# Weight transfers of a two-layer attention and expert kernel eight chunks ahead from the head, and a fused form of the clipped experts

## The chip, the cores and the metric

The kernel runs on all 8 cores of one Trainium2 chip. Each core takes 2 of 16 sequences and computes them alone; no core waits for another. The time is that of the slowest core, in microseconds (us), the median of several runs. In the profile the engines are PE (TensorE's matmuls; PEld is its weight load), DVE (VectorE), ACT (ScalarE), POOL (GpSimd) and SP (SyncE, which only issues transfers here).

## The reference

Each sequence has 128 tokens of 256 channels, x, and a context of the same size. Four blocks follow one another, all in float32:

1. an attention of x on the context over channels, 8 heads (`a`, layer 0), added to x with a factor gamma;
2. 16 clipped experts, 4 chosen for each token (`b`): with g and u the gate and up projections plus biases, `g = min(g, 7)`, `u = clip(u, -7, 7)`, `h = (u + 1) * g * sigmoid(1.702 g)`, then the down projection, weighted by the router's softmax over the chosen four, and a down bias;
3. an attention in which each of 8 groups attends to the tokens and to the context (`c`, with 8-bit rounding of the tokens and of the outputs), and a causal attention with rotary positions (`d`, 4 groups);
4. 8 experts of twice the width, 2 chosen for each token (`e`), `h = silu(x w1) * (x w3)`.

## The kernel before

**Weights in chunks.** Every product with weights is made of bfloat16 parts: the upper part of a weight (rounded) and the lower one (the weight minus its upper part). All weights are cut into 60 chunks in the order of use: 0 to 15 for `b` (1,536 columns), 16 to 19 (`x`, 1,024) for the keys and values of the context, 20 to 35 for `c` (1,280), 36 to 43 for `d` (in turn 1,536 and 1,024), 44 to 59 for `e` (1,536). A ring of 16 slots in SBUF holds both parts. The class `Weights` makes a chunk in three steps:

- `load`: a transfer issued by GpSimd writes the upper part, rounding on the way;
- `negate`: ScalarE writes minus the upper part into the place of the lower one, and raises `negated`;
- `lower`: a second transfer issued by GpSimd adds the float32 weights to it, which leaves the lower part.

`load(n)` waits until the slot's old chunk is used and until chunk n-4 is negated; `lower(n)` waits until chunk n is negated and the lower part of n-4 has landed. `fetch(n)` is `lower(n)` and then `load(n + 4)`. In every stage GpSimd issues `fetch(FIRST + u + 4)` in step u and ScalarE negates chunk `FIRST + u + 5`, so a lower part is issued four steps before its use, an upper one eight, and a negation stands one step ahead of the transfer that needs it. The first upper part is loaded in the second half of `a`.

**Order of the work.** Each engine has one program in order, written by `ticks`: in tick t it runs the pieces (lag, f) as f(t - lag), in the order of the list. A piece begins with its waits, and what stands behind it on that engine waits too. In `b` the pieces of an expert u are: `project` (24 matmuls of 256 columns, TensorE), `clip` (VectorE: gate bias and upper limit, L717), `gates` (ScalarE, Sigmoid, L543), `up` (ScalarE, bias, L530), `clip_up` (VectorE, both limits, L724), `glu` (GpSimd, gate times sigmoid, L493), `gated` (VectorE, L730), `first_part` (ScalarE, L553) and `second_part` (GpSimd, L498), which split h in two bfloat16 parts, `down` (12 matmuls, two steps later) and `add` (VectorE, L756). In `e` they are `project`, `gates` (L545), `swiglu` (VectorE, L738), `first_part`, `second_part`, `down` (one step later) and `add`.

**Seam between `b` and `c`.** `ContextHeads` projects the context (8 fills, L795). ScalarE evacuates fills 0 to 4 and negates one chunk behind each of the first four; only then does it write the normed tokens for `c` (`m_gate`, L991), from which VectorE's rounding and the first projection of `c` follow.

**Causal attention.** In `d` GpSimd runs in each step `fetch`, and then the rotation of the queries and of the key (L1181), for which TensorE's turn of that step (L1252) waits. ScalarE's list is concat, value, evac_qk, evac_prob, negate, exps.

**Small parameters.** SyncE issues 26 transfers in all, the two outputs included: x, context, and then 18 small tables (L89), all on one semaphore, for which VectorE waits in step 3's `update` of `a` (L323).

## Time and profile before

| what | us |
|---|---|
| median of 3 runs (lowest, highest) | 422.51 (421.24, 424.08) |
| the profiled execution, its own time | 420.56 |
| its span on the slowest core (core 7) | 418.8 |
| spans of the other cores | 411.7 to 415.7 |
| `a`, first layer's attention | 0 to 50 |
| `b`, clipped experts: projections | 57 to 131 |
| seam, then `c`, `d`, `e` | 131 to 157, to 272, to 338, to the end |
| GpSimd's wait for the variance ahead of `d`, of `e` | 8.9, 15.6 |
| GpSimd's waits for the rotary products in `d`, 7 in all | 20.7 |
| VectorE's waits for the Silu in `e`, 16 in all | 49.1 |

Transfers by chunk, KB in each of the two parts, and median us from issue to landing of upper and lower part: `b` 384 (14.0, 14.7), `x` 256 (16.7, 12.1), `c` 320 (10.4, 6.5), `d` 384 (7.7, 6.8) and 256 (6.2, 5.6), `e` 384 (8.4, 10.3).

A line of the timeline gives the start and the length in us, engine, line of the code, operation, tile written and tile read with their shapes, the count of instructions merged, and in brackets how long the engine had been idle and what ended that. A line of windows gives the length of a stretch, the busy time of each engine in it with the count of instructions, TensorE's granted clock as a share of full speed, the mean busy share of the 16 DMA engines and what they moved.

### The profile page before, as it was taken

To read this page: it belongs to the slowest core of one execution; us is meant where nothing else is said; L and a number is where in the kernel's file an instruction comes from. 1 tells how busy PE (TensorE), PEld (TensorE's weight loads), DVE (VectorE), ACT (ScalarE), POOL (GpSimd) and SP (SyncE) were. 2 spreads that over 40 slices of the span, in tenths; PEclk is the share of its full clock that TensorE was granted. 3 is DMA by queue.
4 is the path that set the end of the run, shared out by engine and by line. 5 is a ranking of instruction groups with operands and counts; after the bars stand their busy time and mean duration, and the time that the engine had idled before them with its cause. 6 is when DMAs were issued, how large, how long until landed. Compare 5 with 4: busy or idle time off the path is not lost.

```text
span 418.8 us, 7974 instructions; the slowest of 8 cores (411.7 to 418.8 us)
## 1 busy us (share of the span) xinstructions
PE 359.1 (86%) x2720; PEld 277.3 (66%) x2720; DVE 263.1 (63%) x804; ACT 273.6 (65%) x626; POOL 225.9 (54%) x280
## 2 busy tenths in 40 slices
PE   7899789987799917688999997788999879998795
PEld 3566358776677405677888886536767558887683
DVE  5574246887888347779999999865647362232222
ACT  3667647877666585799999997227767526665431
POOL 4747727887697622476657664156354024664322
PEclk9999969999999976999999999999999989999997
DMA  3007999999999896868887874029988024999920
GB/s 86 13 3 101 143 155 157 154 161 153 158 157 159 110 147 96 117 82 120 123 104 108 125 106 72 1 31 149 134 119 130 19 24 73 156 156 159 151 40 26
DMA packets 20952, 44.81 MB, mean 107 GB/s; under 512 B 4384, under 2 KB 5424, under 8 KB 20912
## 3 DMA queue, kind: packets, MB, share of 16 engines
q0 software_dynamic: 17280, 43.00, 71.7%
q1 hardware_dynamic: 3632, 1.31, 1.4%
q8 instruction: 22, 0.36, 0.4%
q14 instruction: 18, 0.15, 0.1%
HBM read 87.03 MB, written 0.26 MB: 208 GB/s over the span
## 4 chain that ended last, share of the span: by engine, by line
PE 24%; DVE 21%; issue 17%; POOL 15%; DMA 14%; ACT 6%; SPq 0%; POOLq 0%; DVEq 0%; ACTq 0%
POOL ca_rstd L1173 5%; DMA w_lower<-in_e_w 4%; DVE ca_nq L1430 4%; PE ps L590 4%; DMA w_lower<-in_b_w 4%; DMA w_upper<-in_e_w 3%; DVE ca_stats L1404 3%; POOL w_lower L195 3%; PE ps L1239 3%; PE ps L1260 3%; PE ps L370 3%; DVE m_hid L724 2%; POOL m_hT L498 2%; DMA w_upper<-in_b_w 2%; PE ps L392 2%
## 5 line engine op out<-in xcount | busy, mean ns | idle before, releaser
L184 ACT ACTIVATE w_lower<-w_upper 128x1536 bf16<-128x1536 bf16 (+2 forms) x60 | 82.4, 1373 | 23.9 <-DMA w_upper<-in_b_w 9.9
L590 PE MATMUL ps<-m_XT,w_upper 128*128 128x256 bf16 x512 | 89.1, 280 | 10.3 <-DMA w_lower<-in_b_w 6.7
L590 PE MATMUL ps<-m_XT,w_lower 128*128 128x256 bf16 x256 | 71.4, 279 | 0.0
L590 PEld LDWEIGHTS ps<-m_XT,w_upper 128*128 128x128 bf16 x512 | 50.2, 100 | 21.1 <-DMA w_lower<-in_b_w 9.4
L498 POOL TENSOR_TENSOR m_hT<-m_hid,m_hT 128x512 bf16<-128x512 f32 x32 | 39.3, 1228 | 30.2 <-ACT m_hT L553 30.0
L627 PE MATMUL ps<-w_upper,m_hT 128*128 128x256 bf16 x256 | 44.3, 275 | 4.2 <-POOL m_hT L498 4.0
L738 DVE TENSOR_TENSOR m_hid<-ps,m_sig 128x512 f32<-128x512 f32 x16 | 11.1, 691 | 49.1 <-ACT m_sig L545 49.1
L1239 PE MATMUL ps<-w_upper,ct_xs 128*128 128x256 bf16 (+1 forms) x256 | 36.3, 258 | 2.3 <-DVE ct_xs L1018 2.3
L553 ACT ACTIVATE m_hT<-m_hid 128x512 bf16<-128x512 f32 x32 | 20.1, 629 | 24.0 <-DVE m_hid L738 12.2
L627 PE MATMUL ps<-w_lower,m_hT 128*128 128x256 bf16 x128 | 35.2, 275 | 0.0
L1153 POOL TENSOR_TENSOR ca_prob<-ca_prob,ca_rsum 128x512 f32<-128x512 f32 x16 | 16.8, 1050 | 32.9 <-DVE ca_rsum L1462 32.9
L1173 POOL TENSOR_TENSOR ca_rstd<-ca_var,half 128x6 f32<-128x6 f32 x16 | 22.0, 1376 | 21.2 <-DVE ca_var L1422 21.2
L724 DVE TENSOR_SCALAR m_hid<-m_hid 128x512 f32<-128x512 f32 x16 | 25.2, 1578 | 12.5 <-ACT m_hid L530 12.5
L627 PEld LDWEIGHTS ps<-w_upper,m_hT 128*128 128x128 bf16 x256 | 24.5, 98 | 9.8 <-POOL m_hT L498 7.0
L1239 PE MATMUL ps<-w_lower,ct_xs 128*128 128x256 bf16 (+1 forms) x128 | 29.8, 257 | 0.0
L1361 ACT ACTIVATE ca_qk<-ps,cs_hw 128x256 f32<-128x256 f32 (+1 forms) x64 | 27.8, 540 | 2.5 <-PE ps L1252 2.5
L590 PEld LDWEIGHTS ps<-m_XT,w_lower 128*128 128x128 bf16 x256 | 25.7, 100 | 3.5
L1239 PEld LDWEIGHTS ps<-w_upper,ct_xs 128*128 128x128 bf16 x256 | 23.8, 102 | 6.1 <-DVE ct_xs L1018 1.9
L493 POOL TENSOR_TENSOR m_sig<-m_gate,m_sig 128x512 f32<-128x512 f32 x16 | 22.5, 1409 | 7.8 <-ACT m_sig L543 7.8
L1350 ACT ACTIVATE ca_prob<-ps,ca_nmax 128x128 f32<-128x128 f32 x64 | 22.9, 380 | 5.6 <-DVE ca_nmax L1455 5.1
L1181 POOL TENSOR_TENSOR da_nq<-da_ra,da_rb 128x512 f32<-128x512 f32 (+1 forms) x16 | 13.9, 893 | 20.7 <-DVE da_rb L1446 20.7
L271 POOL TENSOR_TENSOR a_prob<-a_prob,a_rsum 128x512 f32<-128x512 f32 x16 | 17.2, 1076 | 11.5 <-DVE a_rsum L312 11.5
(233 smaller groups left out, 955.2 us busy)
## 6 DMA issues: line engine op xcount, KB each, us to landing
w_upper<-in_b_w POOLq DMA_DIRECT2D x16, 384.0 KB, 14.0
w_lower<-in_b_w POOLq DMA_DIRECT2D x16, 384.0 KB, 14.7
w_upper<-in_e_w POOLq DMA_DIRECT2D x16, 384.0 KB, 8.4
w_lower<-in_e_w POOLq DMA_DIRECT2D x16, 384.0 KB, 10.3
w_upper<-in_c_w POOLq DMA_DIRECT2D x16, 320.0 KB, 10.4
w_lower<-in_c_w POOLq DMA_DIRECT2D x16, 320.0 KB, 6.5
w_upper<-in_d_w POOLq DMA_DIRECT2D x4, 384.0 KB, 7.7
w_lower<-in_d_w POOLq DMA_DIRECT2D x4, 384.0 KB, 6.8
```

The costliest lines, as they stand in the source:

```text
L184: act.activation(self.parts[1][:, s, cols], self.parts[0][:, s, cols], ACT.Copy, scale=-1.0).then_inc(self.negated, 1)
L271: pool.tensor_tensor(prob[:, s], prob[:, s], rsum[:, s, :, None].to_broadcast([P, DC, D]), ALU.mult).then_inc(prob_ok, 1)
L493: pool.tensor_tensor(sig[:, s, :], gate[:, s, :], sig[:, s, :], ALU.mult).then_inc(glu_ok, 1)
L498: pool.tensor_tensor(hT[:, s, 1].rearrange("p f t -> p (f t)"), hid[:, s, :], hT[:, s, 0].rearrange("p f t -> p (f t)"), ALU.subtract).the ...
L553: act.activation(hT[:, s, 0].rearrange("p f t -> p (f t)"), hid[:, s, :], ACT.Copy).then_inc(h_hi, 1)
L590: mm = pe.matmul(GU[:, 2 * (u % 2) + half, blocks(f)], w.part(a, FIRST + u, at, at + P), XT[:, b, ch, :], start=(ch == 0 and (a, b) == PRO ...
L627: mm = pe.matmul(OUT[:, e % 2 * B + t, 0:D], hT[:, u % 2, b, f, t * P:(t + 1) * P], w.part(a, FIRST + u, at, at + D), start=(part == 0 and ...
L724: dve.tensor_scalar(hid[:, s, :], hid[:, s, :], 7.0, -7.0, ALU.min, ALU.max).then_inc(clip_ok, 1)
L1173: pool.tensor_tensor(rstd[:, p, :], var[:, p, :], k.half[:, 0:NH], ALU.pow).then_inc(rstd_ok, 1)
L1239: mm = pe.matmul(QKV[:, bank, lo * P:hi * P], tokens(which, xpart, ch, b), weights, start=(ch == 0 and (wpart, xpart) == PRODUCTS[0]), sto ...
L1350: ins = act.activation(prob[:, p, h, :], S[:, h * P:(h + 1) * P], ACT.Exp, bias=nmax[:, p, h:h + 1], scale=-1.0, accum_out=sums[:, p, h:h ...
L1361: ins = act.activation(qk[:, p, a:b, :].rearrange("p h d -> p (h d)"), TQ[:, a // 4, a % 4 * P:(a % 4 + b - a) * P], ACT.Identity, bias=hw ...
```

## The change

Transfers. Four uppers are loaded at the head, behind the first root; in `a` a pair (lower n, upper n + 4) is issued every second step, and VectorE makes the negations 0 to 8 there (`negate_on_vector`). In `b` and in the seam all runs eight chunks ahead instead of four. In `c`, `d` and `e` three tables say in which step GpSimd issues which chunk and ScalarE negates which (step -1 stands ahead of the norm).

Clipped experts. silu(1.702 g) is 1.702 g sigmoid(1.702 g), so the router's weights are divided by 1.702 (`share`). VectorE adds a bias already raised by one and takes the limit of 8 straight from PSUM (`clip_up`), and the lower limit, -6, is taken with the product (`gated`). ScalarE's `up` and GpSimd's `glu` go.

```diff
-    AHEAD = 4
     LEAD = 4
+    BEFORE = 8
+    LOADS = {
+        "c": {**{u: [32 + u] for u in range(4)}, **{u: [27 + u] for u in range(9, 16)}},
+        "d": {-1: [43, 44], 0: [45, 46], 1: [47], 2: [48, 49], 3: [50], 4: [51], 5: [52], 6: [53], 7: [54]},
+        "e": {-1: [55, 56], 0: [57], 1: [58], 2: [59]},
+    }
+    LOWERS = {
+        "c": {**{u: [28 + u] for u in range(8)}, 13: [36], 14: [37], 15: [38]},
+        "d": {-1: [39, 40], 0: [41, 42], 1: [43], 2: [44, 45], 3: [46], 4: [47], 5: [48], 6: [49], 7: [50]},
+        "e": {-1: [51, 52], **{u: [53 + u] for u in range(7)}},
+    }
+    NEGATES = {
+        "c": {**{u: [29 + u] for u in range(7)}, 11: [36], 12: [37], 13: [38], 14: [39], 15: [40]},
+        "d": {0: [41, 42], 1: [43, 44], 2: [45], 3: [46, 47], 4: [48], 5: [49], 6: [50], 7: [51]},
+        "e": {-1: [52], **{u: [53 + u] for u in range(7)}},
+    }
...
+    def negate_on_vector(self, dve, n):
+        s, cols = self.cols(n)
+        dve.wait_ge(self.upper_in[n % self.RING], 16 * (n // self.RING + 1))
+        dve.tensor_scalar(self.parts[1][:, s, cols], self.parts[0][:, s, cols], -1.0, None,
+                          ALU.mult).then_inc(self.negated, 1)
...
+    def planned(self, pool, tag, u):
+
+        for n in self.LOWERS[tag].get(u, ()):
+            self.lower(pool, n)
+        for n in self.LOADS[tag].get(u, ()):
+            self.load(pool, n)
+
+    def negate_planned(self, act, tag, u):
+        for n in self.NEGATES[tag].get(u, ()):
+            self.negate(act, n)
...
         root(0)
+        for n in range(w.LEAD):
+            w.load(pool, n)
...
         def fetch(u):
-            w.fetch(pool, u - (STEPS - w.AHEAD))
+            if u % 2 == 0:
+                w.fetch(pool, u // 2)
...
-        ticks(STEPS, [(-1, measure), (-1, query), (0, minimum), (1, reciprocal), (1, cross_scales), (5, update)])
+        def negate(u):
+            if u % 2 == 0:
+                w.negate_on_vector(dve, u // 2)
+        ticks(STEPS, [(-1, measure), (-1, query), (0, minimum), (1, reciprocal), (1, cross_scales), (3, negate),
+                      (5, update)])
+        w.negate_on_vector(dve, w.BEFORE)
...
-        def negate(u):
-            w.negate(act, u - (STEPS - w.AHEAD - 1))
-        ticks(STEPS, [(1, exps), (3, evacuate), (3, negate)])
+        ticks(STEPS, [(1, exps), (3, evacuate)])
...
         def fetch(u):
-            w.fetch(pool, FIRST + u + w.AHEAD)
-        ticks(STEPS, [(0, fetch), (1, second_part), (0, glu)] if m.clipped else [(0, fetch), (0, second_part)])
+            if m.clipped:
+                w.fetch(pool, w.BEFORE + u)
+            else:
+                w.planned(pool, tag, u)
+        ticks(STEPS, [(0, fetch), (1, second_part)] if m.clipped else [(0, fetch), (0, second_part)])
...
-                ins = act.activation(sig[:, s, :], gate[:, s, :], ACT.Sigmoid, scale=1.702)
+                ins = act.activation(sig[:, s, :], gate[:, s, :], ACT.Silu, scale=ALPHA)
...
-        ticks(STEPS, [(1, first_part), (0, gates), (0, up), (0, negate)] if m.clipped
+        ticks(STEPS, [(1, first_part), (0, gates), (0, negate)] if m.clipped
               else [(0, gates), (0, first_part), (0, negate)])
...
         def clip_up(u):
             s = u % 2
-            dve.wait_ge(up_ok, u + 1)
-            dve.tensor_scalar(hid[:, s, :], hid[:, s, :], 7.0, -7.0, ALU.min, ALU.max).then_inc(clip_ok, 1)
+            if u >= 2:
+                dve.wait_ge(h_lo, u - 1)
+            for f in range(FC):
+                ins = dve.tensor_scalar(hid[:, s, blocks(f)], GU[:, 2 * s + 1, blocks(f)], up_bias[:, u, f:f + 1],
+                                        LIMIT + 1.0, ALU.add, ALU.min)
+            ins.then_inc(up_ok, 1)
...
-            ticks(STEPS, [(0, clip), (1, bias_add), (LAG + 1, add), (0, clip_up), (0, gated)])
+            ticks(STEPS, [(0, clip), (0, clip_up), (1, bias_add), (LAG + 1, add), (0, gated)])
...
                 if f < self.CHUNKS:
-                    w.negate(act, FIRST + f + w.AHEAD + 1)
+                    w.negate(act, FIRST + f + w.BEFORE + 1)
```

## Rows read from the trace of the kernel before

**Rows 1.** Windows by stage: experts `b`, seam, cross-attention.
```profile
57.00:131.00 74.00, 65.77 (x553) 54.28 (x551) 58.11 (x99) 50.39 (x78) 55.36 (x58) 0.96 1.06 157
131.00:157.00 26.00, 15.73 (x86) 7.90 (x84) 12.81 (x30) 17.86 (x30) 12.73 (x17) 0.89 0.95 135
157.00:272.00 115.00, 99.28 (x863) 86.56 (x864) 102.62 (x441) 93.04 (x261) 59.93 (x62) 0.97 0.68 96
```
**Rows 2.** The page's DMA queues: packets, MB, share of 16 engines over the span.
```profile
q0 software_dynamic: 17280, 43.00, 71.7%
q1 hardware_dynamic: 3632, 1.31, 1.4%
```
**Rows 3.** Source line 176, the upper loads: first and last start, issue to landing.
```profile
L176 POOL DMA_DIRECT2D w_upper<-in_b_w x16: 573/830/1195, 32.4 to 93.3; - x16
...
DMA to landing us min/median/max: 4.5/10.1/18.6
```
**Rows 4.** Timeline of the seam between the clipped experts and cross-attention.
```profile
142.33 0.77 PE L906 MATMUL ps<-ident,m_norm 128*128 128x128 f32 x4 [0.91 <-DVE m_norm L857]
...
148.52 1.27 ACT L184 ACTIVATE w_lower<-w_upper 128x1280 bf16<-128x1280 bf16 x1 [2.91 <-DMA w_upper<-in_c_w]
...
150.17 3.75 ACT L991 ACTIVATE m_gate<-ps,cs_norm 128x256 bf16<-128x256 f32 x8
```
**Rows 5.** Timeline of ScalarE in the last expert stage: three of its gates.
```profile
374.63 0.60 ACT L545 ACTIVATE m_sig<-ps 128x512 f32<-128x512 f32 x1 [0.57 <-PE ps L590]
...
378.56 0.60 ACT L545 ACTIVATE m_sig<-ps 128x512 f32<-128x512 f32 x1
...
398.36 0.60 ACT L545 ACTIVATE m_sig<-ps 128x512 f32<-128x512 f32 x1 [2.57 <-PE ps L590]
```
**Rows 6.** Timeline of the head: first root, last small load, first update.
```profile
4.00 0.57 POOL L256 TENSOR_TENSOR a_rstd<-a_rstd,half 128x1 f32<-128x1 f32 x1
...
11.57 0.42 SPq L89 DMA_DIRECT2D s_b_db<-in_b_db  x1
...
23.74 0.46 DVE L323 SCALAR_TENSOR_TENSOR x<-ps,s_gamma,x 64x256 f32<-64x256 f32 x1
```
**Rows 7.** Timeline of the first attention's end: ScalarE's last negation, TensorE's last matmuls.
```profile
47.06 1.48 ACT L184 ACTIVATE w_lower<-w_upper 128x1536 bf16<-128x1536 bf16 x1 [0.69 <-DMA w_upper<-in_b_w]
...
49.08 1.05 PE L392 MATMUL ps<-a_probT,a_vT 128*32 128x256 f32 x4 [1.61 <-ACT a_probT L350]
```
**Rows 8.** Timeline of VectorE: gate clips of experts 2 and 15, a bfloat16 operation.
```profile
71.33 0.87 DVE L717 TENSOR_SCALAR m_gate<-ps,s_b_bias 128x256 f32<-128x256 f32 x2
...
131.16 0.87 DVE L717 TENSOR_SCALAR m_gate<-ps,s_b_bias 128x256 f32<-128x256 f32 x2
...
152.13 0.43 DVE L920 TENSOR_SCALAR m_gate<-m_gate 128x1024 bf16<-128x1024 bf16 x1 [9.53 <-ACT m_gate L991]
```
**Rows 9.** Timeline of GpSimd: a lower and an upper issued back to back.
```profile
351.22 0.89 POOL L195 DMA_DIRECT2D w_lower<-in_e_w  x1 [0.44 <-ACT w_lower L184]
351.82 0.84 POOL L176 DMA_DIRECT2D w_upper<-in_e_w  x1
```
**Rows 10.** Timeline of causal attention's first steps: negation, turns, rotations of step 1.
```profile
280.33 1.05 ACT L184 ACTIVATE w_lower<-w_upper 128x1024 bf16<-128x1024 bf16 x1
...
282.96 0.71 PE L1252 MATMUL ps<-ident,da_nq 128*128 128x128 f32 x5
...
283.94 1.75 POOL L1181 TENSOR_TENSOR da_nq<-da_ra,da_rb 128x512 f32<-128x512 f32 x2
...
287.85 0.71 PE L1252 MATMUL ps<-ident,da_nq 128*128 128x128 f32 x5
```
**Rows 11.** Timeline of the last expert stage's step 0: gates, negation, second part.
```profile
347.49 0.60 ACT L545 ACTIVATE m_sig<-ps 128x512 f32<-128x512 f32 x1 [1.41 <-PE ps L590]
...
349.45 1.47 ACT L184 ACTIVATE w_lower<-w_upper 128x1536 bf16<-128x1536 bf16 x1
...
349.63 1.15 POOL L498 TENSOR_TENSOR m_hT<-m_hid,m_hT 128x512 bf16<-128x512 f32 x1 [7.64 <-ACT m_hT L553]
```

More of the change, by code:

```diff
@@ L167, in load @@
     def load(self, pool, n):
-        if not 0 <= n < len(self.chunks):
-            return
         r, (s, cols) = n % self.RING, self.cols(n)
@@ L176, in load @@
         pool.dma_start(self.parts[0][:, s, cols], self.chunks[n]).then_inc(self.upper_in[r], 16)
+    def negate_on_vector(self, dve, n):
[3 more added lines that the diff above has]
+                          ALU.mult).then_inc(self.negated, 1)
     def negate(self, act, n):
-        if not 0 <= n < len(self.chunks):
-            return
         s, cols = self.cols(n)
+        if n == self.BEFORE + 1:
+            act.wait_ge(self.negated, n)
         act.wait_ge(self.upper_in[n % self.RING], 16 * (n // self.RING + 1))
@@ L187, in lower @@
     def lower(self, pool, n):
-        if not 0 <= n < len(self.chunks):
-            return
         r, (s, cols) = n % self.RING, self.cols(n)
@@ L462, in moe @@
         wT = sb("wT", [P, T])
-        (zeroed, route_ok, wt_turned, wt_ok, bias_ok, bias_used, gate_ok, up_ok, clip_ok, glu_ok) = k.sems(tag, (
-            "zeroed route_ok wt_turned wt_ok bias_ok bias_used gate_ok up_ok clip_ok glu_ok"))
+        up_bias = sb("up_bias", [P, E, FC])
+        share = sb("share", [P, B, E])
+        (zeroed, route_ok, wt_turned, wt_ok, bias_ok, bias_used, gate_ok, up_ok, share_ok) = k.sems(tag, (
+            "zeroed route_ok wt_turned wt_ok bias_ok bias_used gate_ok up_ok share_ok"))
+    else:
+        share = route
     if out is not None:
@@ L488, in _ @@
             pool.memset(wT[:], 0.0).then_inc(zeroed, 1)
-        def glu(u):
-            s = u % 2
-            pool.wait_ge(sig_ok, u + 1)
-            pool.tensor_tensor(sig[:, s, :], gate[:, s, :], sig[:, s, :], ALU.mult).then_inc(glu_ok, 1)
         def second_part(u):
@@ L516, in _ @@
         act.activation(route[:], route[:], ACT.Exp).then_inc(exp_ok, 1)
-        act.activation(warm[:], k.half[:, 0:1], ACT.Sigmoid if m.clipped else ACT.Silu)
+        act.activation(warm[:], k.half[:, 0:1], ACT.Silu)
         if m.clipped:
@@ L664, in _ @@
             moments(g)
+        if m.clipped:
+            dve.tensor_scalar(up_bias[:], bias[:, :, 1, :], 1.0, None, ALU.add).then_inc(share_ok, 1)
         for g in range(B):
@@ L706, in _ @@
             last.then_inc(route_ok, 1)
+            dve.wait_ge(route_ok, 1)
+            dve.tensor_scalar(share[:], route[:], 1.0 / ALPHA, None, ALU.mult).then_inc(share_ok, 1)
         else:
@@ L722, in clip_up @@
             s = u % 2
-            dve.wait_ge(up_ok, u + 1)
-            dve.tensor_scalar(hid[:, s, :], hid[:, s, :], 7.0, -7.0, ALU.min, ALU.max).then_inc(clip_ok, 1)
+            if u >= 2:
[4 more added lines that the diff above has]
+            ins.then_inc(up_ok, 1)
         def gated(u):
             s = u % 2
-            dve.wait_ge(clip_ok, u + 1)
-            dve.wait_ge(glu_ok, u + 1)
-            dve.scalar_tensor_tensor(out=hid[:, s, :], in0=hid[:, s, :], scalar=1.0, in1=sig[:, s, :],
-                                     op0=ALU.add, op1=ALU.mult).then_inc(h_ok, 1)
+            dve.wait_ge(up_ok, u + 1)
+            dve.wait_ge(sig_ok, u + 1)
+            dve.scalar_tensor_tensor(out=hid[:, s, :], in0=hid[:, s, :], scalar=1.0 - LIMIT, in1=sig[:, s, :],
+                                     op0=ALU.max, op1=ALU.mult).then_inc(h_ok, 1)
         def swiglu(u):
@@ L752, in add @@
             dve.wait_ge(w.used, FIRST + u + 1)
+            if m.clipped and u == 0:
+                dve.wait_ge(share_ok, 2)
             if e:
@@ L834, in fetch, with double_norm @@
     def fetch(self, pool, i):
-        self.w.fetch(pool, self.FIRST + i + self.w.AHEAD)
-def double_norm(k: Kernel, tag, first, second, scope, src_ok, heads=None):
+        self.w.fetch(pool, self.FIRST + i + self.w.BEFORE)
+def double_norm(k: Kernel, w: Weights, tag, first, second, scope, src_ok, heads=None):
     x, ident, ps, block = k.x, k.ident, k.ps, k.block
@@ L1040, in __init__ @@
         fin_ok, hi_ok, self.lo_ok = k.sems("dt", "fin_ok hi_ok lo_ok")
-        TP, turned, first_norm = double_norm(k, "d", *norms, scope, src_ok)
+        TP, turned, first_norm = double_norm(k, w, "d", *norms, scope, src_ok)
         cols = lambda g: slice(g * P, (g + 1) * P)
```

35 lines of the change are left out of this document (19 added, 16 removed).

## The prediction

> **What bounds the kernel now.** I read the windows by stage first, then the chain of waits, then the timeline engine by engine at each seam. The kernel has no single bound. The first expert stage (57 to 131 us) and the seam behind it (131 to 157) have the DMA engines busy all the time [rows 1], at 157 and 135 GB/s; the weight queue carries 43.0 of the 44.3 MB [rows 2]. But nothing of it runs before 32.4 us, when the first weight chunk is issued [rows 3]. In the seam ScalarE negates chunk after chunk in program order; it has waited 2.91 us for an upper half at 148.52, and only at 150.17 does it reach the tokens of the cross-attention, whose turns began at 142.33 [rows 4]. Cross-attention is paced by VectorE (102.6 of 115 us busy) [rows 1] and causal attention by TensorE. In the last expert stage a step takes 3.93 us (374.63 to 378.56) until uppers come late: 378.56 to 398.36, four intervals, take 19.8 us where the pace makes 15.7 [rows 5].
>
> **Part 1: transfers from the head.** Before the seam ends, ScalarE must have negated upper 24 now, and upper 28 after the change, behind lower 24: 29 uppers and 25 lowers, at the sizes of the table (16 chunks of 384 KB, 4 of 256, the rest 320) 18,816 KB, 19.3 MB. At 157 GB/s [rows 1] that is 123 us. The first upper is issued behind the root at 4.6 us [rows 6]; the shortest time from issue to landing is 4.5 us [rows 3], 2.5 of it data at that rate, so data start near 6.5; the small parameters take about 2 us of engine time (1.4% of the span is 5.9 us for all of queue 1, of which this is the later part) [rows 2]. The queue never runs dry: a pair (786 kB, 5.0 us) is issued every second step of the first attention, 4.96 us. So upper 28 lands at 8 + 123 + 1 = 132, and negation (1.3) and one evacuation (0.5) bring the tokens' start to **134 us, where it was 150.2: 16 us less**.
>
> The compute path must not be later. The first attention ends at 50.1 now; ScalarE's four negations, 1.5 us each, stand in its last steps, the last waiting 0.69 us for its upper and holding up the final evacuation by which TensorE waits 1.61 us [rows 7]. Without them I put the last matmul near 45.9. VectorE makes eight negations instead: 0.43 us for 1,024 elements [rows 8] makes about 0.65 for 1,536, in ticks where it idles over 1 us. GpSimd issues a pair per two ticks; lower and upper take 0.60 + 0.84 us [rows 9], 0.3 us more than it has free ahead of the next scaling, eight times: 2 us back. Net 2 us earlier. In the expert stage a step takes (131.16 - 71.33)/13 = 4.60 us [rows 8], TensorE needs 3.93 [rows 5]. The new vector work (0.87 gate, 0.87 up, 0.87 add, 0.7 product, from the gate's row [rows 8], the product by size) is 3.3 us and no longer stands between two ScalarE and one GpSimd operations, so TensorE sets the step: 13 x 0.67 = 8.7 us. The last clip of the gate then starts at 131.2 - 10.7 = 120.5, and the turns' end, now 12.0 us behind it (143.1) [rows 4], lets ScalarE begin the tokens at 132.5. Compute and DMA meet within 1.5 us; DMA is later. Silu costs what Sigmoid does (both 512 elements, table load 1.3 us, hidden): the fused limits are worth what the step is, and it is already counted.
>
> **Part 2: cross-attention.** Its loads move, its VectorE pace doesn't: 0.
>
> **Part 3: causal attention loses.** In the plan, lower 41 and 42 are issued in step 0, and negated by ScalarE in that same step; before, each lower was negated one step ahead. The wait stands on GpSimd, and the rotation of step 0 is queued behind it. Negation of 41 starts at 280.33 (1.05 us), 42 follows (1.48, the price of 1,536 elements): done 282.8. Add 0.3 us for the semaphore (350.92 to 351.22) [rows 9, 11], lower 42 0.6, uppers 45 and 46 0.6 + 0.75: the rotation starts at 285.1, not 280.95 by its own data, and ends 1.7 us later (its duration, as at 283.94). TensorE's turn, now at 282.96, goes to 286.8 [rows 10]: **3.9 us**. Step 1: evacuation 3.9 late, negation 43 (1.05), 0.3, lower, upper (1.35), rotation (1.7): its turn, now 287.85, goes to 292.6, 4.8 in all. Step 2 has negation 45 and three issues, and its turn comes 6.2 late. Step 3: 6.4. From step 4 on negations are ahead again. TensorE is the bound here, nothing gives it back: **+6.5 us** (bounds 0, if another slack covers it, and 9).
>
> **Part 4: the last expert stage.** The same lockstep in steps 0 to 6: lower 53+u waits for negation 53+u, which ScalarE does behind the first part of that step, and GpSimd's second part, for which the down matmuls wait, is queued behind the lower. Now the second part runs at 349.63, 2.1 us behind the end of its projection (347.5, where ScalarE's wait for TensorE ends); after, behind negation (349.45 + 1.47), 0.3, lower and upper (0.6 + 0.84, or lower alone 0.85) and 1.15 of its own: 353.7, 6.25 us after that end (5.75 without an upper) [rows 9, 11]. With E(u) the end of a projection, E(u+2) = max(E(u+1), E(u) + 6.25 or 5.75) + 3.94. From E(0) = 347.5 and E(1) = 350.1 (24 of a step's 36 matmuls later), E(2) and on are 357.7, 361.7, 367.9, 371.9, 377.6, 381.6, 387.3, where the pace of 3.93 has 378.4. That is 8.9 us lost; the DMA waits of 19.80 - 15.72 = 4.1 us go, since only nine lowers and five uppers remain at the stage's head. **Net +4.8 us.** The issues ahead of both norms cost nothing: GpSimd waits 8.9 and 15.6 us there (table of times); at the last, lower 52 behind ScalarE's new negation may cost 0.3.
>
> **Sum.** -16 + 0 + 6.5 + 4.8 = -4.7 us on the profiled execution's own 420.6 (span 418.8 and 1.8 around it): 415.9. The median of the runs is 2.0 above the profiled one, 422.5, so the same kernel in the median stands near 417.8; I say **417**. This case alone: 411 to 422.
>
> **Rivals.**
> *The lockstep costs nothing* (slack that the recursion doesn't see, or ScalarE ahead): -16 - 4.1 = -20: 402. For it: GpSimd idles 20.7 us ahead of the rotations of causal attention (table of times). Against: a second part ends 3.3 us behind its projection now and is wanted 3.9 behind it, which leaves 0.6. 20%.
>
> *The small parameters starve* (slower). Eighteen small loads, the last issued at 11.57 us, now land in an empty machine; VectorE takes them as given at 23.74 (the first update) [rows 6]. After the change they share 16 engines with four uppers and three pairs. A weight packet takes 0.717 x 418.8 x 16 / 17,280 = 0.28 us [rows 2]; a small load has 9 packets an engine (3,632/16/26), so if packets alternate one to one, 18 x 9 x 0.28 = 45 us. The weights issued by then (10 transfers) are out at 35, the small ones land at 38: VectorE stands 15 us, TensorE 13. The compute path comes to 146, the gain to 4, and the sum to -4 + 6.5 + 4.8 = +7.3: 430. It decides from 2 us on; beyond 7 us the kernel is slower. For it: nothing of the trace mixes the two queues. Against: queue 1 needs only 2 us of engine time. The Trainium skill (DMA: Bandwidth & Descriptors, Queues, rings and completion order) says that each engine serves its queues in turn, packet by packet, and that a packet may hold many descriptors; by that rule the starving is real where both kinds of packet are single rows, and near 5 us, and harmless, where a small load is one packet. No row here shows which. 22%.
>
> *The rate doesn't hold*: from the head all cores draw at once beside attention, or GpSimd's issue falls behind, and the seam gains 6 instead of 16: +5, 428. 8%.
>
> The forecast's own case has 50%.
>
> **Chances.** About 1% (4 us) is what a measurement can tell from no change. Faster: 0.50 x 0.58 + 0.20 = 0.49. Slower: 0.50 x 0.05 + 0.22 x 0.65 + 0.08 x 0.6 = 0.22. Same: 0.29. Range 402 to 429: it takes in the case of no lockstep cost and nearly all of the starving.
>
> **What would show it.** Right: the tokens' first ScalarE operation near 134; DMA engines full from 7 to 145 us; expert steps of 3.95 us with no wait for weights; in causal attention a GpSimd wait for ScalarE's negation in front of lower 42 and 45, and TensorE idle in front of its turns; in the last stage second parts 5 to 6 us behind their projections. Wrong: the first update of VectorE late by more than 2 us, waiting for a small load; the last stage at 3.93 us a step from its beginning.

## The result: slower by 4.8%

The kernel after the change takes 442.9 us in the median, the kernel before, beside it, 422.5: a ratio of 1.048 with a 95% interval of 1.044 to 1.053. Some executions fall in a slower state, in which the cores of a die show a lower clock, and ratios and medians here leave them out. The profiled run is 441.6 us, its span 439.9. The prediction said 417, with 402 to 429 as its range, so sign and range both missed. The experiments ran on several chips, on which the kernel before takes 416.9 to 422.5 us; ratios below are always to its runs on the same chip.

**The page after.** Its chain of waits now holds a small load (`s_b_db`) and SyncE's issue line L89, which had no share before (by engine, then by line):

```profile
PE 31%; issue 18%; DVE 16%; POOL 16%; DMA 8%; ACT 7%; SPq 4%; POOLq 0%; DVEq 0%; ACTq 0%
PE ps L625 13%; PE ps L662 6%; DMA s_b_db<-in_b_db 5%; POOL ca_rstd L1224 4%; DVE ca_nq L1481 4%; SPq L89 3%; DVE ca_stats L1455 3%; POOL w_lower L213 3%; DMA w_upper<-in_c_w 3%; POOL m_hT L535 3%; POOL w_upper L190 2%; PE ps L1348 2%; PE ps L1311 2%; DVE ca_y L1520 2%; POOL a_prob L302 2%
```

**The head (answers to [rows 6]).** The timelines of SyncE and of VectorE on core 6, the slowest: start us, us, engine, line, operation, in brackets the idle time before it and its releaser.

```profile
11.73 0.61 SPq L89 DMA_DIRECT2D s_d_sin<-in_d_sin  x1
...
13.08 3.07 SPq L89 DMA_DIRECT2D s_e_rb<-in_e_rb  x1
16.19 2.62 SPq L89 DMA_DIRECT2D s_e_chan<-in_e_chan  x1
18.86 2.25 SPq L89 DMA_DIRECT2D s_b_db<-in_b_db  x1
...
40.59 0.47 DVE L355 SCALAR_TENSOR_TENSOR x<-ps,s_gamma,x 64x256 f32<-64x256 f32 x1 [14.83 <-DMA s_b_db<-in_b_db]
```

The last small load is issued 7.3 us later than before and lands 21.6 us after its issue (3.0 before). VectorE's first update stands 14.83 us for it. On core 2 the same load, issued at 17.0, lands after 5.5 us, and the update runs without any wait:

```profile
26.55 0.45 DVE L355 SCALAR_TENSOR_TENSOR x<-ps,s_gamma,x 64x256 f32<-64x256 f32 x1
```

**The seam (answers to [rows 4]).** ScalarE on core 6, then the same two operations on core 2:

```profile
151.48 1.27 ACT L204 ACTIVATE w_lower<-w_upper 128x1280 bf16<-128x1280 bf16 x1 [2.59 <-DMA w_upper<-in_c_w]
153.14 3.29 ACT L1042 ACTIVATE m_gate<-ps,cs_norm 128x256 bf16<-128x256 f32 x7
```
```profile
138.35 1.27 ACT L204 ACTIVATE w_lower<-w_upper 128x1280 bf16<-128x1280 bf16 x1 [2.53 <-DMA w_upper<-in_c_w]
...
140.00 3.74 ACT L1042 ACTIVATE m_gate<-ps,cs_norm 128x256 bf16<-128x256 f32 x8
```

On both the tokens stand behind a negation whose upper comes last. Core 2 shows the seam without the stall at the head: 140.0, where its own tokens came at 148.9 before. So the stall is worth 13.1 us, and without it the early transfers win 8.9.

**Causal attention (answers to [rows 10])**, GpSimd and TensorE in step 0 and 1, and **the last expert stage (answers to [rows 11])**, ScalarE, GpSimd and TensorE:

```profile
285.44 0.92 POOL L213 DMA_DIRECT2D w_lower<-in_d_wo  x1 [4.73 <-ACT w_lower L204]
286.81 0.87 POOL L213 DMA_DIRECT2D w_lower<-in_d_w  x1 [0.45 <-ACT w_lower L204]
288.46 2.01 POOL L1232 TENSOR_TENSOR da_nq<-da_ra,da_rb 128x512 f32<-128x512 f32 x2
...
290.62 0.92 PE L1303 MATMUL ps<-ident,da_nq 128*128 128x128 f32 x5 [3.75 <-POOL da_nq L1232]
...
298.38 0.71 PE L1303 MATMUL ps<-ident,da_nq 128*128 128x128 f32 x5
```
```profile
360.64 0.60 ACT L577 ACTIVATE m_sig<-ps 128x512 f32<-128x512 f32 x1 [1.94 <-PE ps L625]
...
363.98 0.58 ACT L577 ACTIVATE m_sig<-ps 128x512 f32<-128x512 f32 x1
...
364.37 0.92 POOL L213 DMA_DIRECT2D w_lower<-in_e_w  x1 [10.73 <-ACT w_lower L204]
364.98 0.88 POOL L190 DMA_DIRECT2D w_upper<-in_e_w  x1
365.54 1.50 POOL L535 TENSOR_TENSOR m_hT<-m_hid,m_hT 128x512 bf16<-128x512 f32 x1
...
367.09 0.61 PE L662 MATMUL ps<-w_upper,m_hT 128*128 128x256 bf16 x2 [3.87 <-POOL m_hT L535]
...
374.08 0.60 ACT L577 ACTIVATE m_sig<-ps 128x512 f32<-128x512 f32 x1 [6.77 <-PE ps L625]
```

GpSimd waits for a negation of its own step, and the rotation or the second part that TensorE needs is queued behind it. That is the *lockstep* that the prediction named: GpSimd and ScalarE are tied together step by step.

**Where 21.1 us of span come from**, read off the first and last instruction of each stage: start of the clipped experts +13.2; that stage, 73.5 to 61.3 us, -12.2; its end to the tokens +2.0; cross-attention and its tail +0.8; causal attention, from the first `dt_finT` to its last projection, 44.2 to 53.4, +9.2; last expert stage 66.5 to 75.5, +9.0; the joints between them -0.9.

The stage of the clipped experts differs between the cores of one run: 70.7 to 74.3 us before (median 72.3) and 60.2 to 63.5 after (median 61.6), so the change takes 10.7 us off it in the median and 12.2 between the slowest cores.

The same readings for the kernels that were run (slowest core of each profile unless named; us). b: first and last projection of the clipped experts; d and e: the lengths just named. Each kernel is explained with its experiment below.

| kernel | b | tokens | first of cross | d | e | ratio to before |
|---|---|---|---|---|---|---|
| before | 57.2 to 130.7 | 150.2 | 157.2 | 44.2 | 66.5 | 1 |
| after | 70.4 to 131.7 | 153.1 | 160.2 | 53.4 | 75.5 | 1.048 |
| after, core 2 | 56.4 to 118.0 | 140.0 | 147.1 | 53.5 | 75.2 | |
| smalls_first | 61.7 to 125.8 | 147.7 | 154.7 | 53.4 | 75.6 | 1.041 |
| late_fetch | 71.3 to 135.6 | 152.7 | 159.8 | 48.5 | 62.5 | 1.017 |
| experts_alone | 55.9 to 131.7 | 151.3 | 158.4 | 44.2 | 64.2 | 1.000 |
| gamma_own | 57.1 to 119.3 | 141.4 | 148.5 | 53.5 | 75.4 | 1.028 |
| gamma_late | 56.6 to 118.5 | 139.8 | 146.8 | 49.4 | 61.4 | 0.984 |
| uppers_only | 57.1 to 119.1 | 141.5 | 148.6 | 53.6 | 75.8 | (one run, 429.4 to 417.6) |
| transfers_alone | 68.3 to 135.8 | 154.1 | 161.1 | 52.9 | 75.9 | 1.057 |
| d_later | 55.2 to 117.9 | 139.5 | 146.5 | 48.0 | 61.4 | 0.976 |
| tokens_first | 57.6 to 119.1 | 131.5 | 148.5 | 47.3 | 61.4 | 0.979 |
| before_tokens | 56.9 to 127.5 | 140.5 | 156.3 | 44.1 | 65.7 | 0.999 |
| tokens_zeros | 56.9 to 117.1 | 129.9 | 140.5 | 49.8 | 61.3 | 0.971 |
| before_zeros, core 1 | 56.9 to 127.9 | 140.7 | 149.7 | 44.2 | 64.8 | 0.995 |

### The profile page after: what moved, and what is told of

Read it like the earlier page. It is cut to its first block, busy times and chain, and to the rows that moved or that the text cites. A ratio compares the mean times of both kernels' runs of the same rounds, so it can differ in the third digit from the quotient of the medians.

```text
span 439.9 us, 7923 instructions; the slowest of 8 cores (423.6 to 439.9 us)
## 1 busy us (share of the span) xinstructions
PE 362.2 (82%) x2711; PEld 282.2 (64%) x2720; DVE 265.2 (60%) x831; ACT 250.5 (57%) x585; POOL 209.5 (48%) x264
## 3 DMA queue, kind: packets, MB, share of 16 engines
q1 hardware_dynamic: 3632, 1.31, 1.5%
## 4 chain that ended last, share of the span: by engine, by line
PE 31%; issue 18%; DVE 16%; POOL 16%; DMA 8%; ACT 7%; SPq 4%; POOLq 0%; DVEq 0%; ACTq 0%
PE ps L625 13%; PE ps L662 6%; DMA s_b_db<-in_b_db 5%; POOL ca_rstd L1224 4%; DVE ca_nq L1481 4%; SPq L89 3%; DVE ca_stats L1455 3%; POOL w_lower L213 3%; DMA w_upper<-in_c_w 3%; POOL m_hT L535 3%; POOL w_upper L190 2%; PE ps L1348 2%; PE ps L1311 2%; DVE ca_y L1520 2%; POOL a_prob L302 2%
## 5 line engine op out<-in xcount | busy, mean ns | idle before, releaser
L204 ACT ACTIVATE w_lower<-w_upper 128x1536 bf16<-128x1536 bf16 (+2 forms) x51 | 68.6, 1352 | 19.4 <-DMA w_upper<-in_c_w 15.5
L625 PEld LDWEIGHTS ps<-m_XT,w_upper 128*128 128x128 bf16 x512 | 51.5, 101 | 8.0 <-DVE m_XT L716 0.7
L535 POOL TENSOR_TENSOR m_hT<-m_hid,m_hT 128x512 bf16<-128x512 f32 x32 | 43.7, 1366 | 26.5 <-ACT m_hT L585 26.5
L213 POOL DMA_DIRECT2D w_lower<-in_e_w x16 | 15.3, 956 | 50.9 <-ACT w_lower L204 50.8
L406 PE MATMUL ps<-ctxn,a_qm 128*128 128x256 f32 x64 | 18.6, 418 | 15.7 <-DVE a_qm L332 15.7
L577 ACT ACTIVATE m_sig<-ps 128x512 f32<-128x512 f32 x16 | 9.5, 596 | 33.9 <-PE ps L625 33.9
L302 POOL TENSOR_TENSOR a_prob<-a_prob,a_rsum 128x512 f32<-128x512 f32 x16 | 19.8, 1252 | 17.5 <-DVE a_rsum L344 17.5
L585 ACT ACTIVATE m_hT<-m_hid 128x512 bf16<-128x512 f32 x32 | 20.0, 626 | 13.8 <-DVE m_hid L785 12.2
```

The costliest lines, as they stand in the source:

```text
L204: act.activation(self.parts[1][:, s, cols], self.parts[0][:, s, cols], ACT.Copy, scale=-1.0).then_inc(self.negated, 1)
L213: pool.dma_start(self.parts[1][:, s, cols], self.chunks[n], accum_op=ALU.add).then_inc(self.lower_in[r], 16)
L302: pool.tensor_tensor(prob[:, s], prob[:, s], rsum[:, s, :, None].to_broadcast([P, DC, D]), ALU.mult).then_inc(prob_ok, 1)
L406: mm = pe.matmul(S[:, u % SLOTS, c * D:(c + 1) * D], qm[:, u % SLOTS, c * P:(c + 1) * P], ctxn[:, b, :], start=True, stop=True)
L535: pool.tensor_tensor(hT[:, s, 1].rearrange("p f t -> p (f t)"), hid[:, s, :], hT[:, s, 0].rearrange("p f t -> p (f t)"), ALU.subtract).the ...
L585: act.activation(hT[:, s, 0].rearrange("p f t -> p (f t)"), hid[:, s, :], ACT.Copy).then_inc(h_hi, 1)
```

## The experiments

Two theories stood after the first comparison: the small parameters starve behind the weights and the lockstep costs the rest, against causes of another kind (the transfers' rate, the granted clock, the experts' new work).

### 1. The small parameters

**smalls_first.** The four head uppers go to step 4 behind a wait for all small loads; the pairs come one pair-slot later.

```diff
-        for n in range(w.LEAD):
-            w.load(pool, n)
         pool.wait_ge(k.ctx_hi, 1)
...
         def fetch(u):
+            if u == 0:
+                pool.wait_ge(k.small_in, k.SMALL)
+                for n in range(w.LEAD):
+                    w.load(pool, n)
-            if u % 2 == 0:
-                w.fetch(pool, u // 2)
+            elif u % 2 == 0:
+                w.fetch(pool, u // 2 - 1)
+            elif u == STEPS - 1:
+                w.fetch(pool, w.BEFORE - 1)
```

VectorE's negations shift by the same slot.

> The kernel after, but GpSimd issues the first four uppers at step 4 of the first attention (near 15.5 us instead of 4.9) behind a wait for all the small parameters, and every pair one pair-slot (5 us) later. Theory of starving: the last small load lands near 15 us as in the kernel before (11.57 + 3.0), VectorE does not wait, the first attention ends near 57 instead of 70.4; the weight queue starts 10 us later but no longer stands behind the stalled attention, so the tokens of the cross-attention come at 148 to 154 and the kernel takes 437 to 444: the stall is then gone and yet little is won, since the queue is the bound of the seam. Rival (the weights do not starve the small loads; their own issue is slow): the last small load still lands past 26 us and GpSimd's wait pushes everything back, above 450. Rival (compute bounds the seam): tokens 13 us earlier, 430.

Measured: 1.041 (1.037 to 1.044). GpSimd and VectorE in its timeline:

```profile
14.46 2.43 POOL L190 DMA_DIRECT2D w_upper<-in_b_w  x4 [0.36 <-DMA s_b_db<-in_b_db]
...
55.20 0.56 DVE L195 TENSOR_SCALAR w_lower<-w_upper 128x1536 bf16<-128x1536 bf16 x1 [4.19 <-DMA w_upper<-in_b_w]
```

With no weights in front the last small load is there by 14.46 and the first attention ends 13.6 us earlier (50.5 for 64.1). Only 5 us of that reach the tokens (147.7 for 153.1): the queue starts 10 us later, and VectorE now waits for upper 8 ahead of the experts' norm.

**uppers_only.** Head uppers at 4.9 us as after the change, pairs and negations one slot later (the first branch above only returns).

> The kernel after, with the four uppers at the head (4.9 us) but each pair of the first attention one pair-slot (5 us) later, the first at 20.5 us. Theory (small and weight packets share each engine in turns): the four uppers hold 32 packets an engine of 0.28 us, 9 us in all, so the last small load lands between 16 and 24 us and VectorE's first update waits under 1 us, on core 6 too; SP's last issue comes at 12 to 15 us, not 18.9. Rival (any weight transfer in front starves the small ones in full): still over 5 us of waiting on the cores of die 1, last small load past 30.

Measured: 429.4 us in its one run, beside 417.6. Its slowest core, the issue and then the transfer (KB, us to landing):

```profile
15.18 0.58 SPq L89 DMA_DIRECT2D s_b_db<-in_b_db  x1
...
s_b_db<-in_b_db SPq DMA_DIRECT2D x1, 16.0 KB, 6.0
```

On the eight cores it is issued at 15.2 to 18.1 and lands at 20.3 to 23.0 us; no core's first update waits for it. With nothing in front it landed by 14.5, with four uppers near 22, with uppers and pairs at 40.5 on core 6. The delay grows with the weight packets that are in flight beside the small loads, which is what sharing each engine packet by packet would do. What the DMA engines do between two packets no run shows directly, and the amount stays open: with uppers and pairs too the load landed at 22.5 on core 2. That the weights cause the delay is shown; that the turns are packet by packet is argued.

**gamma_own.** The order of all transfers as after the change; the load of gamma, the one small table that the update reads, raises a semaphore of its own, and only the wait changes. The making of the cross scales, which needs the other tables, moves to the last step.

```diff
-            if u == 3:
-                dve.wait_ge(k.small_in, k.SMALL)
+            if u == 3:
+                dve.wait_ge(k.gamma_in, 16)
...
-            if u == STEPS // 2:
+            if u == STEPS - 1:
                 k.cross.make(dve)
```

> The kernel after, with gamma loaded on a semaphore of its own, for which VectorE's first update waits; the making of the cross scales, which needs other small parameters, moves from step 8 of the first attention to step 15. The weights still go out from 4.9 us. The run with the small parameters first has shown the stall gone (first attention ends at 50.3 instead of 64.1) but was only 3 us faster in all, since its weight queue starts 10 us later. Theory (the stall comes from one wait for the last small load, the order of the transfers can stay): the first attention ends near 50, the expert stage near 119 to 124, the tokens of the cross-attention at 140 to 147, and the time is 1.02 to 1.03 of the kernel before. Rival (with the stall gone the queue of the weights is the bound and its start earns nothing): tokens at 148 to 150 as with the small parameters first, ratio 1.035 to 1.045. Rival (the expert stage needs the other small loads and waits instead): first projection later than 62.

Measured: 1.028 (1.027 to 1.030). The first attention ends at 48.2, 1.9 us before the kernel before does, and the expert stage starts at 57.1. In the seam ScalarE still waits for the queue:

```profile
139.76 1.27 ACT L206 ACTIVATE w_lower<-w_upper 128x1280 bf16<-128x1280 bf16 x1 [2.19 <-DMA w_upper<-in_c_w]
...
141.42 3.74 ACT L1044 ACTIVATE m_gate<-ps,cs_norm 128x256 bf16<-128x256 f32 x8
```

So one wait cost 2% of the time by the ratios (1.048 to 1.028, some 8 us); the profiles have the tokens 11.7 us earlier (141.4 for 153.1). The two kernels ran on different chips, and the size stays between these two. Eighteen small loads were waited for where VectorE needed one. The other half and more of the loss, 2.8%, stays with the stall gone.

### 2. The lockstep

**late_fetch.** The kernel after, with GpSimd's order changed in two places.

```diff
-        ticks(STEPS, [(0, fetch), (1, second_part)] if m.clipped else [(0, fetch), (0, second_part)])
+        ticks(STEPS, [(0, fetch), (1, second_part)] if m.clipped else [(0, second_part), (0, fetch)])
...
-            ticks(STEPS, [(0, fetch), (0, rotate(0)), (0, rotate(1))])
+            ticks(STEPS, [(0, rotate(0)), (0, rotate(1)), (0, fetch)])
```

> The kernel after, with two edits of order on GpSimd alone: in causal attention the planned transfers of a step stand behind its two rotations, in the last expert stage behind the second part. Theory (lockstep: the lower waits for a negation of the same step, and rotation or second part is queued behind it): the 9.2 us that causal attention lost and the 8.8 us of the last stage come back nearly whole: 425 to 429 us; last-stage steps 3.93 us apart from the second one on. Rival (part of both is the low granted clock at 290 to 300 us and at the head of the last stage, or transfers landing late): 432 to 440, with TensorE still idle in front of its turns or downs. Rival (GpSimd's waits only move to the next step): 441 to 444.

Measured: 1.017 (1.012 to 1.022). Last stage 62.5 us instead of 75.5, causal attention 48.5 instead of 53.4. GpSimd in the last stage, where the second part now runs ahead of the lower:

```profile
355.00 1.16 POOL L535 TENSOR_TENSOR m_hT<-m_hid,m_hT 128x512 bf16<-128x512 f32 x1 [7.74 <-ACT m_hT L585]
356.60 0.92 POOL L213 DMA_DIRECT2D w_lower<-in_e_w  x1 [0.44 <-ACT w_lower L204]
```

The last stage is 4.0 us shorter than before the change: the DMA waits of [rows 5] are gone, as the prediction had them (4.1). That is for the slowest core; on the other seven the kernel before has 63.7 to 65.4 us there. The lockstep itself cost 13.0. In causal attention half of the loss stays, 4.3 us: a miss of the expectation.

**gamma_late**: both edits together.

> The edits of the last run and those of the late fetch together (planned transfers behind the rotations and behind the second part on GpSimd). Theory (the two causes are apart and add up): the late fetch gave 3.1% of the kernel before, so this is 0.985 to 1.0, with tokens at 140 to 147, causal attention 46 to 49 us from its first evacuation to its last projection, the last stage 62.5. Rival (less than the sum, as the low granted clock in causal attention grows with the weights issued there): 1.00 to 1.01.

Measured: 0.984 (0.979 to 0.989). 1.048 less 0.020 and 0.031 makes 0.997; it came out better than the sum. In the profiles gamma's own wait is again worth more than 0.020: the tokens come at 139.8 where late_fetch has 152.7. What stays in causal attention (core 1), first on ScalarE, then in two windows (length, busy time of PE, PEld, DVE, ACT, POOL, granted clock, DMA share, GB/s):

```profile
285.04 1.48 ACT L206 ACTIVATE w_lower<-w_upper 128x1536 bf16<-128x1536 bf16 x1 [3.57 <-DMA w_upper<-in_e_w]
```
```profile
283.00:288.00 5.00, 2.52 (x18) 1.55 (x15) 0.05 (x1) 2.96 (x10) 2.13 (x5) 1.00 1.04 136
288.00:293.00 5.00, 4.09 (x23) 3.32 (x24) 3.14 (x9) 3.83 (x7) 3.00 (x5) 0.66 1.08 160
```

ScalarE waits 3.57 us for upper 45; the exponentials are queued behind that wait, TensorE is busy half of 283 to 288, and in the 5 us after it its granted clock is 0.66, between the two levels. The next turn stands 11.6 us behind the one before it, where the kernel before has 6.6. This wait is new: in the kernel after the change no core has one for an upper in causal attention. The lockstep had hidden it.

**d_later**: gamma_late, and from step 2 on the negations, lowers and loads of causal attention's plan stand up to one step later (the table of negations is shown; the other two change alike).

```diff
-        "d": {0: [41, 42], 1: [43, 44], 2: [45], 3: [46, 47], 4: [48], 5: [49], 6: [50], 7: [51]},
+        "d": {0: [41, 42], 1: [43, 44], 3: [45, 46], 4: [47, 48], 5: [49], 6: [50], 7: [51]},
```

> The kernel with gamma on its own semaphore and the planned transfers behind rotation and second part, and the plan of causal attention one step later from its third step on: negations 45 and 46 in step 3 (ScalarE waited 3.6 us for upper 45 in step 2, issued at 275 and landed at 285, and the exponentials stood behind it), lowers 44 and 46 one step later too. Theory (what the late fetch left of the loss in causal attention, 49.4 us against 44.2 in the kernel before, is this wait of ScalarE for an upper that the queue has not brought, and the low granted clock behind it): 44 to 46 us there, ratio 0.970 to 0.977 where the kernel without the shift had 0.984. Rival (the queue is late whatever the order, the wait moves to step 3 or to the last stage): 0.980 to 0.986.

Measured: 0.976 (0.969 to 0.984), causal attention 48.0 us where 44 to 46 were expected. ScalarE still waits for uppers there, 4.9 us in two places; the later one:

```profile
304.74 1.48 ACT L206 ACTIVATE w_lower<-w_upper 128x1536 bf16<-128x1536 bf16 x1 [2.73 <-DMA w_upper<-in_e_w]
```

The turns of step 3 and 4 are now in their place, and the gap of 10.5 us stands ahead of step 5's (297.9 to 308.4), right where this wait ends. The ratio's interval overlaps that of gamma_late, so this edit alone shows no gain for certain. The wait moved rather than went, and the loss of 3.8 us moved with it, which speaks for the wait as its cause.

### 3. What the expert stage was bound by

**experts_alone**: the kernel before with the new clipped experts. **transfers_alone**: the kernel after with the old ones. The code exchanged is that of the diff's `moe`, without its lines for loads, lowers and negations (or with these alone).

> The kernel before with the clipped experts of the kernel after (silu, fused limits, VectorE does both clips), transfers as before. Theory A (the first expert stage of the kernel before is paced by its chain over ScalarE, GpSimd and VectorE, 4.60 us a step): steps of 3.93 to 4.2 us, the stage 5 to 8 us shorter; the tokens stay behind the weight queue at 150, so the kernel takes 418 to 423. Theory B (that stage is paced by the weight queue, which is busy all the time at 157 GB/s): steps stay at 4.6 to 5.0 us, TensorE waits for lowers instead, 421 to 424. Rival on the other side: VectorE's up clip delays its gate clip, over 426.

> The kernel after with the clipped experts of the kernel before (Sigmoid, up on ScalarE, glu on GpSimd, clamp in two steps). Theory (with weights ahead the old expert's chain over ScalarE and GpSimd paces the stage at about 4.6 us a step, which the run of the experts alone could not show because the weight queue paced it there): steps of 4.4 to 4.8 us, stage 8 to 12 us longer than the 61.3 after, tokens at 156 to 164, ratio 1.055 to 1.075. Rival (the stage was paced by the weights alone): steps of 3.93 us, ratio 1.045 to 1.05 as the kernel after.

Measured: 1.000 (0.997 to 1.002) and 1.057 (1.056 to 1.059). TensorE's waits in the expert stage of experts_alone (us in total, times, longest):

```profile
PE ps L580 <- DMA w_lower<-in_b_w: 13.5, 12, 2.3
```

The new experts alone leave the stage at 75.8 us (median of the cores 72.2, as before the change): TensorE waits for lowers twice as long as before (6.7 us). The transfers alone bring 67.5 (median 66.4), both 61.3. So the queue and the chain over four engines bound that stage at nearly the same pace; either remedy alone was hidden, or half hidden, by the other. In transfers_alone the longest waits are of the chain:

```profile
ACT m_hT L595 <- DVE m_hid L775: 13.2, 14, 1.5
DVE m_hid L769 <- ACT m_hid L572: 10.8, 14, 1.4
```

The stage is 4.2 us a step there, below the 4.4 to 4.8 expected.

### 4. The seam

**tokens_first**: d_later, and the negations 25 to 28 behind the tokens in ScalarE's order. **before_tokens**: the same with 22 to 24 in the kernel before. The edit of tokens_first:

```diff
             for f in range(5):
                 self.evacuate(act, f)
-                if f < self.CHUNKS:
-                    w.negate(act, FIRST + f + w.BEFORE + 1)
...
             for f in range(5, heads.FILLS):
                 heads.evacuate(act, f)
+            for f in range(0, 2):
+                w.negate(act, heads.FIRST + f + w.BEFORE + 1)
             for v in range(KINDS):
...
+            for f in range(2, heads.CHUNKS):
+                w.negate(act, heads.FIRST + f + w.BEFORE + 1)
```

> The same kernel, and ScalarE's four negations 25 to 28 no longer stand ahead of the tokens of the cross-attention: two stand behind the making of the tokens, two behind their first parts. Theory (the seam is bound by the weight queue only because ScalarE does its work in program order): the tokens come at 132 to 134 instead of 141, cross-attention has its weights all the same (it drew about 110 GB/s), ratio 0.950 to 0.960. Rival (cross-attention then waits for lowers that are 8 us less far ahead): TensorE waits for weights in its first groups, ratio 0.965 to 0.977.

> The kernel before, transfers and experts untouched, with three of its four negations of the seam (22 to 24) behind the tokens of the cross-attention in ScalarE's order. Theory (in the kernel before, too, the order of ScalarE makes the queue the bound of the seam; the turns began at 142.3 and the tokens only at 150.2): tokens at 143.5 to 145, ratio 0.984 to 0.988, and so the 16 us that the change was to win there had another 6 us in them that need no earlier transfers. Rival (weights for the first groups of the cross-attention come later than they are wanted, since the queue is behind): tokens at 144 but first projections waiting, ratio 0.995 to 1.005.

Measured: 0.979 (0.972 to 0.986), no better than d_later, and 0.999 (0.995 to 1.003). The tokens came 8.0 and 9.7 us earlier, but the first projection did not. ScalarE and TensorE's wait in tokens_first:

```profile
131.52 3.75 ACT L1042 ACTIVATE m_gate<-ps,cs_norm 128x256 bf16<-128x256 f32 x8 [1.15 <-PE ps L957]
```
```profile
PE ps L1252 <- POOL ca_zeros L1215: 12.8, 1, 12.8
```

TensorE waits for a fill of zeros that GpSimd has behind lower 27, and that lower waits for a negation which now stands last. A wait that neither theory named took the whole gain, in the kernel before as well (11.7 us).

**tokens_zeros, before_zeros**: that lower, and the load issued with it, go behind the zeros.

```diff
-            for i in range(1, heads.CHUNKS):
+            for i in range(1, heads.CHUNKS - 1):
                 heads.fetch(pool, i)
...
         pool.memset(zeros[:], 0.0).then_inc(consts, 1)
+        if cross:
+            heads.fetch(pool, heads.CHUNKS - 1)
```

> The kernel with the tokens ahead of the negations, and GpSimd's last transfer of the seam (lower 27, which waits for a negation that now stands behind the tokens' first parts) moved behind the fill of the zeros that TensorE waits for. With the tokens at 131.5 TensorE waited 12.8 us for those zeros and the first projection of the cross-attention came at 148.5. Theory (that wait in GpSimd's queue took the whole gain): first projection at 139 to 141, ratio 0.957 to 0.966. Rival (weights of the first groups are late by as much): TensorE or GpSimd waits for lowers, first projection at 144 or later or a slower cross-attention, ratio 0.970 to 0.980.

> The kernel before with its transfers as they are, three of the seam's negations behind the tokens, and its last lower of the seam behind the zeros. Without that second edit the tokens came at 140.5 instead of 150.2 and TensorE waited 11.7 us for the zeros. Theory (the seam of the kernel before was never bound by the queue as such, only by ScalarE's and GpSimd's order; so the gain of the earlier transfers there needs none of them): first projection at 148 to 150 instead of 157.2, ratio 0.978 to 0.985. Rival (here, without weights ahead, cross-attention waits for lowers): first projection near 148 but a longer cross-attention, ratio 0.990 to 1.000.

Measured: tokens_zeros 0.971 (0.966 to 0.976), 404.9 us in the median, the fastest of all; first projection 140.5 where d_later has 146.5, as expected. The ratio is above the 0.957 to 0.966 expected, and its interval overlaps that of d_later; in the profiles 4.7 of the 6 us are left at the end of the last stage (394.6 for 399.3). Half of the wait remains:

```profile
PE ps L1254 <- POOL ca_zeros L1215: 6.5, 1, 6.5
```

before_zeros is unclear: 0.995 (0.984 to 1.005), above the 0.978 to 0.985 expected. Core 1 is read beside core 1 of the kernel before (clocks 0.975 and 0.971): first projection 149.7 for 153.8, but the first `dt_finT` only 1.4 us earlier (271.5 for 272.9) and the last stage 64.8 us for 63.6; both spans end within 0.3 us of each other (411.4 and 411.7). On this one core, time won in the seam is given back later. That the missing lead of the weights is the reason was the rival's guess and is not shown.

## Why the prediction was wrong, step by step

- **The wrong case was taken for the likeliest.** "The small parameters starve" was written down with its mechanism, its place (the first update) and its price (VectorE 15 us, TensorE 13, landing at 38) and given 22%. Core 6 shows 14.83, 13.2 and 40.5; the other cores wait 0 to 14.0, so the closeness is that of the slowest core. The first step that failed is the sentence that queue 1 needs only 2 us of engine time, which the main case put into its sum: it counts how long the small packets occupy an engine and not how long they stand beside others. With [rows 2] giving 0.28 us for a weight packet and 9 small packets an engine for each of 18 loads, nothing in the trace of before spoke for the 2 us once both queues are full, and the 9 packets an engine for a small load spoke against the harmless reading, in which a small load is one packet. The Trainium skill (DMA: Bandwidth & Descriptors, Queues, rings and completion order) says that each engine serves its queues in turn, packet by packet. The landings at 14.5, 22 and 40.5 us go the way of that rule and stay below its 45 us; core 2's 22.5 in the same kernel shows that the rule alone does not give the size. The rival's sum was still too low (430 for 442.9), for the reasons below.
- **The stall is not the whole miss.** With it gone (gamma_own) the kernel is still 2.8% slower than before, where the forecast had it 1.3% faster. The other steps below make up that part.
- **Part 1, the seam: 16 us, too large.** Without the stall it is 8.9 (core 2) and 8.8 (gamma_own). The tokens come at 140.0 to 141.4, not 134: by 141 us gamma_own's engines had moved 21.2 MB (150 GB/s over 141 us, below), where the sum counted 19.3 MB at 157 GB/s and 2 us for the small loads. All of queue 1 has 1.31 MB [rows 2]; the rest would be weights in flight behind the last upper wanted, which is not worked out. That the queue would be later than the compute path held, and the compute path's 132.5 is what tokens_first (131.5) and tokens_zeros (129.9) show once ScalarE's order is out of the way. The windows of gamma_own:

```profile
15.00:141.00 126.00, 116.26 (x818) 85.88 (x817) 89.17 (x202) 69.29 (x127) 78.05 (x103) 0.97 1.04 153
0.00:141.00 141.00, 127.72 (x858) 91.91 (x858) 97.96 (x225) 76.43 (x147) 89.43 (x129) 0.98 1.01 150
```

- **The first attention 2 us earlier, the expert stage in TensorE's pace.** Both held where nothing stalls: 48.2 for 50.1, and steps of 3.93 us. The 8.7 us of the stage were 12.2 on the slowest cores and 10.7 in the median, and they needed both edits: experts alone 0, transfers alone 6.0, since the 4.60 us a step of before was set by the chain and the queue together.
- **Cross-attention 0**: 92.2 us from the first to the end of the last projection before, 91.8 after.
- **Part 3, causal attention: 6.5, measured 9.2.** The mechanism is right and its first price exact: counted from the first `dt_finT`, the turns of steps 0 to 3 come 3.9, 6.7, 8.5 and 9.4 us late, where the sum had 3.9, 4.8, 6.2 and 6.4. What is too small is the term for TensorE's work between the turns, taken at the old pace: behind the first idle stretch the granted clock falls. Windows of the kernel after:

```profile
285.00:290.00 5.00, 1.88 (x12) 0.95 (x10) 1.90 (x7) 1.79 (x3) 4.11 (x6) 1.00 0.33 39
290.00:295.00 5.00, 3.52 (x17) 2.91 (x18) 0.00 (x0) 3.08 (x4) 1.89 (x5) 0.60 1.06 157
295.00:300.00 5.00, 4.36 (x23) 2.58 (x22) 3.13 (x9) 2.66 (x12) 2.58 (x4) 0.71 1.06 155
```

late_fetch takes away only 4.9 of the 9.2, as another bound then shows: ScalarE's wait for an upper issued too shortly ahead, with the exponentials behind it, which no core of the kernel after has. How to be rid of it was not found: d_later left 3.8.
- **Part 4, the last stage: lockstep 8.9, measured 13.0; DMA waits 4.1, measured 4.0.** The recursion puts the third gate 10.2 us behind the first, and the trace has 13.4 (360.64 to 374.08). Its delay held: the second part ends at 367.04, 6.4 us behind the first gate, for 6.25. The term that failed is the 3.94 us of a step's 36 matmuls, which took 7.0 (367.09 to 374.08). TensorE was busy 2.13 of 6 us ahead of them, and then its granted clock was 0.59, near the lower of its two levels (1.2 GHz); windows of the kernel after:

```profile
362.00:368.00 6.00, 2.13 (x17) 1.52 (x15) 0.72 (x2) 4.49 (x5) 3.05 (x4) 0.85 0.20 16
368.00:374.00 6.00, 6.00 (x35) 4.46 (x34) 0.00 (x0) 0.00 (x0) 2.23 (x3) 0.59 1.07 160
```

In both stages the sum priced TensorE's idle time, and not the low clock that follows it. Here that is 3.1 of the 4.1 us missed; the other 1.0 is not worked out.
- **Sum.** -4.7 as predicted, +13.1 for the stall, +7 for the seam, +2.7 and +4.2 for the two lockstep stages make +22.3, and the span grew by 21.1.

## What to carry to other kernels

When transfers are moved to the head, ask what else is loaded there and who waits for the last of it: give the one parameter that is needed early its own semaphore. On an in-order queue a transfer that waits for a product of the same step belongs behind the step's work, not ahead of it; that reordering took 13.0 us off one stage here and 4.9 off another. Where a change makes TensorE idle, price the time after the idle stretch too: a step's matmuls took 7.0 us there instead of 3.94. And when a step is freed, look at every queue behind it before counting the gain: three times here (experts alone, late fetch in causal attention, tokens first) a second bound stood right behind the first.

## What was not expected of the hardware

The 0.43 us that SyncE takes to issue a small load grew to 2.25 to 3.07 us for the last three with the weight queue full. Where the weights are never held up by a stall the small loads wait longer still: 29.1 us from issue to landing in gamma_late on core 6. Cores of one program differ much in this: in the kernel after, the first update waited 0, 0.3 and 3.8 us on cores 2, 3 and 1 and 14.8 on core 6; why is open. VectorE's negation of 1,536 elements takes 0.53 us, below the 0.65 of the sum, but 1.20 and 2.26 the first two times. GpSimd is busy beside all three, so the trace doesn't tell why:

```profile
13.14 1.20 DVE L195 TENSOR_SCALAR w_lower<-w_upper 128x1536 bf16<-128x1536 bf16 x1 [0.81 <-DMA w_upper<-in_b_w]
17.55 2.26 DVE L195 TENSOR_SCALAR w_lower<-w_upper 128x1536 bf16<-128x1536 bf16 x1
23.51 0.53 DVE L195 TENSOR_SCALAR w_lower<-w_upper 128x1536 bf16<-128x1536 bf16 x1
```
